# Two PSUM banks for the sums of the values, and two instead of three for the pieces of row maxima, in a causal attention

**Profile.** How to read it: one execution, slowest core, us unless ns; L and a number is a source line. 1 busy time by engine, 2 the same in 40 slices (tenths; PEclk the granted TensorE clock), 3 DMA queues, 4 the chain that set the end, 5 groups by cost and what they waited for, 6 DMA issues and landing times.

```text
span 3086.0 us, 58576 instructions
## 1 busy us (share of the span) xinstructions
PE 2569.6 (83%) x21024; PEld 1445.9 (47%) x21048; DVE 1877.5 (61%) x2799; ACT 1186.9 (38%) x1718; POOL 1339.9 (43%) x873
## 2 busy tenths in 40 slices
PE   6478888888718999998966888888871799999898
PEld 4444555555404555534433355555540355553344
DVE  3558999998693333323535799999968433332353
ACT  1132565565443333322212255656543433332221
POOL 0035888887650000004732488888765100000365
PEclk9589999999858999968987999999986799997799
DMA  4222000000201111113542210000011011111343
GB/s 180 100 69 89 18 12 12 7 2 2 93 17 52 51 51 51 68 55 100 151 126 87 70 32 12 18 7 2 2 63 48 35 52 52 67 51 62 91 128 120
DMA packets 106779, 177.84 MB, mean 58 GB/s; under 512 B 15365, under 2 KB 61446, under 8 KB 104230
## 3 DMA queue, kind: packets, MB, share of 16 engines
q1 hardware_dynamic: 106246, 170.38, 17.0%
q10 hardware_dynamic: 288, 4.19, 0.3%
HBM read 109.39 MB, written 65.01 MB: 57 GB/s over the span
## 4 chain that ended last, share of the span: by engine, by line
PE 49%; POOL 24%; issue 15%; DVE 7%; ACT 2%; DMA 2%; DVEq 1%; POOLq 0%; SPq 0%; ACTq 0%
POOL p_lo L624 19%; PE ps L1603 11%; PE ps L1626 11%; PE ps L1704 4%; PE ps L1707 4%; PE ps L1705 4%; PE ps L1684 2%; PE ps L1683 2%; PE ps L1616 2%; PE ps L1443 1%; PE ps L1583 1%; POOL xf L647 1%; PE ps L1643 1%; PE ps L1381 1%; PE ps L1452 1%
## 5 line engine op out<-in xcount | busy, mean ns | idle before, releaser
L624 POOL TENSOR_TENSOR p_lo<-p 128x1024 f16<-128x1024 f32 (+2 forms) x424 | 776.6, 1854 | 172.6 <-ACT p L776 171.3
L776 ACT ACTIVATE p<-ps 128x1024 f32<-128x1024 f32 (+2 forms) x640 | 569.6, 895 | 334.5 <-PE ps L1516 331.1
L1089 DVE TENSOR_REDUCE row_max<-ps 128x1 f32<-128x512 f32 (+2 forms) x1120 | 609.9, 599 | 75.2 <-PE ps L1455 44.7
L684 POOL TENSOR_TENSOR o_th<-o_th,mu_l 128x512 f32<-128x512 f32 x128 | 195.2, 1551 | 1028.6 <-DMA o_th<-logits_scratch 1028.4
L1452 PE MATMUL ps<-k_stack,q_stack 96*128 96x512 f16 (+3 forms) x1280 | 391.8, 358 | 88.7 <-DVE row_max L1089 67.9
L1516 PE MATMUL ps<-v_stack,p 128*128 128x65 f16 x4352 | 364.7, 197 | 48.5 <-POOL p_lo L624 47.3
L1494 PE MATMUL ps<-q_stack,k_stack 97*128 97x512 f16 (+3 forms) x1280 | 372.8, 362 | 35.9 <-ACT p L776 30.3
L1516 PEld LDWEIGHTS ps<-v_stack,p 128*128 128x128 bf16 x4352 | 315.8, 100 | 106.2 <-POOL p_lo L624 65.2
L1516 PE MATMUL ps<-v_stack,p_lo 128*128 128x65 f16 x4352 | 363.2, 196 | 0.0
L1111 DVE TENSOR_TENSOR p_lo<-p 128x1024 f16<-128x1024 f32 (+1 forms) x216 | 313.7, 1457 | 30.2 <-ACT p L776 30.2
L1626 PE MATMUL ps<-xln_h,o_tl 128*128 128x512 f16 x1024 | 320.2, 379 | 0.1
(11 more groups left out here) (226 smaller groups left out, 4154.6 us busy)
## 6 DMA issues: line engine op xcount, KB each, us to landing
logits_scratch<-l_st SPq DMA_DIRECT2D x64, 512.0 KB, 3.5
o_th<-logits_scratch SPq DMA_DIRECT2D x128, 256.0 KB, 3.2
q_stack<-qk_scratch SPq DMA_DIRECT2D x96, 128.0 KB, 2.9
qk_scratch<-o_tl SPq DMA_DIRECT2D x40, 256.0 KB, 2.2
x_scratch<-xf SPq DMA_DIRECT2D x32, 256.0 KB, 2.0
w_sb<-in_L_ffn_W_dram SPq DMA_DIRECT2D x32, 256.0 KB, 2.9
o_th<-in_L_ffn_W_dram SPq DMA_DIRECT2D x32, 256.0 KB
mu_h<-x_scratch SPq DMA_DIRECT2D x8, 1024.0 KB, 7.9
```

Of the source, the lines that this page charges most:

```text
L624: pool.tensor_tensor(p_lo[:, u % 4, 0:w], p32[:, u % 4, 0:w], p_hi[:, u % 4, 0:w], ALU.subtract).then_inc(lo_pool, 1)
L776: act.activation(p32[:, u % 4, 0:w], scores_of(u, w), ACT.Exp, scale=SM_SCALE).then_inc(exp_done, 1)
L1089: dve.reduce_max(row_max[:, (w // NA + AHEAD) % 2, i, p:p + 1], ps[:, RING_BANK["unit", w], 0:cols], AX.X).then_inc(a_max, 1)
```

**Timings so far.**

- median of 3 runs: 3085.52 us
- lowest, highest: 3085.17, 3087.96 us
- profiled execution, its time: 3087.76 us
- profiled execution, span: 3086.0 us
- TensorE busy in the span: 2569.6 us (83%)
- VectorE busy: 1877.5 us (61%)
- ScalarE busy: 1186.9 us (38%)
- GpSimd busy: 1339.9 us (43%)
- mean granted TensorE clock: 0.894

**Computes.**

```python
def _L0_attn_ref(x, Wq, bq, Wk, bk, Wv, bv, Wo):      # B, T, HID = 2, 2048, 512; H, HKV, D = 16, 4, 32
    q = (x @ Wq + bq).reshape(b, t, H, D)
    k = (x @ Wk + bk).reshape(b, t, HKV, D)
    v = (x @ Wv + bv).reshape(b, t, HKV, D)
    ...
    attn = jnp.einsum('bikgd,bjkd->bkgij', qg, k) * scale
    attn = jnp.where(causal, attn, jnp.finfo(dt).min)
    p = jax.nn.softmax(attn.astype(jnp.float32), axis=-1).astype(dt)
    out = jnp.einsum('bkgij,bjkd->bikgd', p, v).reshape(b, t, H * D)
    return out @ Wo
```

**Change tried.** The sums of the values alternate between banks 4 and 5 by quarter, so the first products of a quarter wait for the evacuation before the last one, and no longer for the last one: the counter `o_evac` starts one higher. The ring of pieces, rows and turns has banks 6 and 7, and an item waits for the item two before it, where it was three.

```diff
-MAX_BANKS = (5, 6, 7)
+MAX_BANKS = (6, 7)
...
-    bank = {item: MAX_BANKS[v % 3] for v, item in enumerate(items)}
-    held = {item: items[v - 3] if v >= 3 else None for v, item in enumerate(items)}
+    bank = {item: MAX_BANKS[v % 2] for v, item in enumerate(items)}
+    held = {item: items[v - 2] if v >= 2 else None for v, item in enumerate(items)}
...
-            act.sem_inc(o_evac, 1)
+            act.sem_inc(o_evac, 2)
...
-                    act.activation(o_un[n % 2][:, 4 * j:4 * j + 4, :], ps[:, 4, 0:4 * VW].rearrange("p (t n) -> p t n", t=4),
+                    act.activation(o_un[n % 2][:, 4 * j:4 * j + 4, :], ps[:, 4 + j % 2, 0:4 * VW].rearrange("p (t n) -> p t n", t=4),
...
-                    dve.wait_ge(o_evac, (b * H + n) * 4 + 5)
+                    dve.wait_ge(o_evac, (b * H + n) * 4 + 6)
...
-                                mm = pe.matmul(ps[:, 4, qt * VW:(qt + 1) * VW], part[:, u % 4, at:at + P], v_stack[:, g, kt, :],
+                                mm = pe.matmul(ps[:, 4 + j % 2, qt * VW:(qt + 1) * VW], part[:, u % 4, at:at + P], v_stack[:, g, kt, :],
```

**Effect.** Slower: a run takes 1.1% more time than it did.

The kernel with the change took 3120.89 us (median of 4 runs, 3118.38 to 3122.28), beside 3085.35 us for the kernel before on the same chip (now the median of 4 runs, one more than above): 35.5 us slower, a ratio of 1.0113 with a 95% interval of 1.0096 to 1.0131.

The account below looks back on a forecast made before the run. It took the coupling between nearly full engines to bound a step in the heads. Zero gain from the sums and 43 us kept of 168 x 0.545 = 92 us made 3128 us, range 3098 to 3172.

Parts of the forecast that it names:

- The alternating sums gain nothing: At a quarter's first products in the heads: no long wait for the 0.38 us evacuation, so gain taken as zero.
- The strongest way to a faster kernel: Evacuation in the path at each of 128 quarters: saves up to 49 us, for 3037 us; chance of faster 0.05.
- Each blocked piece waits one maximum (0.545 us) longer: In the heads, the change adds one row maximum, 0.545 us, to what each blocked piece waits for.
- the 3 steps of 10: Steps with a VectorE low half (1.42 us) before the maxima: 168 of 560, costing 92 us if nothing is caught up.
- What the prediction described: In those 168 steps TensorE stops at the first piece, products come one maximum later, VectorE runs out of pieces once.
- The pieces are all there is to it: The heads' loss was summed from blocked pieces alone, 168 x 0.545 = 92 us before catching up.
- A little under half of 92 us stays: Slack of 12 to 18% on TensorE and GpSimd, 7 to 8% on VectorE, catches up the rest; 43 us stays.

**Why the direction and the size came out, and the place only in part.**

**What the prediction said.** It forecast 3128 us, 43 us slower, within 3098 to 3172; the kernel took 3120.89 us, 35.5 us slower than the 3085.35 us of the kernel before (ratio 1.0113, 1.0096 to 1.0131).

**Main cause.** The ring that holds the pieces of scores for the row maxima lost its third bank, and every item in it now waits for the item two before it. Changing that wait alone, with the banks and the sums left as they were, took 3122.40 us against 3088.03, which is 34.4 us and the whole of the cost. TensorE forms two pieces a step. With three banks it can form both of the next step as soon as VectorE has read the first of this one; with two it can't form the second of the next step until VectorE has read both of this one. Behind a held piece stand, in program order, the products with the values that give the exponential its buffers back. A stretch of the timeline of the kernel with the change (start us, us, engine, line, then the idle before):

```profile
603.32 1.22 DVE L1111 TENSOR_TENSOR p_lo<-p 128x1024 f16<-128x1024 f32 x1
...
604.79 3.53 POOL L624 TENSOR_TENSOR p_lo<-p 128x1024 f16<-128x1024 f32 x2 [2.33 <-ACT p L776]
...
605.62 1.02 DVE L1089 TENSOR_REDUCE row_max<-ps 128x1 f32<-128x512 f32 x2 [0.29 <-PE ps L1452]
...
606.37 0.10 PEld L1452 LDWEIGHTS ps<-k_stack,q_stack 96*128 96x128 f16 x1 [0.50 <-DVE row_max L1089]
606.37 0.67 PE L1452 MATMUL ps<-k_stack,q_stack 96*128 96x512 f16 x2
606.70 0.10 PEld L1452 LDWEIGHTS ps<-k_stack,q_stack 96*128 96x128 f16 x1 [0.23 <-DVE row_max L1089]
...
606.80 1.16 DVE L1089 TENSOR_REDUCE row_max<-ps 128x1 f32<-128x512 f32 x2 [0.15 <-PE ps L1452]
```

VectorE's low half at 603.32 belongs to the step before. At 605.62 VectorE has been idle 0.29 us and takes two maxima with no low half ahead of them, and TensorE's weight loads for the next two pieces wait 0.50 and 0.23 us for them (its matmuls of the scores still run for most of the first wait); then VectorE is idle 0.15 us again. Each waits for the other in turn.

**The alternating sums gain nothing: right.** The prediction took the gain as zero because no wait for an evacuation (0.38 us) showed among the long ones. With the earlier ring waits alone the kernel was no slower than with the whole change (34.4 us against 35.5), so the alternation saved nothing that shows. The trace of the kernel before says the same: over the whole span the products with the values (L1516) waited for these alone, and for no evacuation:

```profile
  POOL p_lo L624: 112.5, 126
  issue: 11.9, 37
  DVE p_lo L1111: 2.1, 5
```

The Trainium skill, PSUM — Partial Sum Buffer, section PSUM bank collisions raise a hardware error, says that accesses of different engines must be guarded by bank (in full, by bank and group of 32 partitions) and not by address. By that rule each sum and each ring item here has a bank to itself, and with all eight in use a bank could only be moved, not added; no run here tests the rule itself. The sum of a quarter fills 260 of a bank's 512 columns.

**The strongest way to a faster kernel, 3037 us if the evacuations were in the path: it did not happen,** for the same reason.

**Each blocked piece waits one maximum (0.545 us) longer, and that costs only in the 3 steps of 10 where VectorE forms a low half before the maxima: half right, and the step that failed.** The wait that was sized did not come. In 450 us of the first batch the waits of the pieces' weight loads for a maximum went from 109 to 217 in number, and from 0.70 to 0.46 us in the mean. And the loss is not confined to those steps. The table sorts what TensorE waited for maxima ahead of the pieces (us, weight loads and matmuls added up, both batches) by whether VectorE had a low half ahead of these maxima.

| kernel | 168 steps behind a low half on VectorE | the other 392 steps |
|---|---|---|
| before | 164.6 | 56.4 |
| with the change | 196.7 | 85.7 |
| pieces alone in two banks, rows and turns in a third | 235.3 | 108.6 |
| VectorE's low halves cut to 64 columns, ring of three banks | 14.9 | 50.1 |
| the same, pieces alone in two banks | 74.9 | 114.8 |
| maxima cut to 64 columns, ring of three banks | 81.7 | 11.8 |
| the same, pieces alone in two banks | 102.2 | 12.3 |

Where the pieces alone lost their bank, 70.8 us of the 123.0 us of new waiting came in the predicted steps, and 52.2 us in the others. What the prediction described is there: in the changed kernel TensorE's weight loads waited at the first piece of a step 186 times instead of 33, and in the steps behind a low half VectorE ran out of pieces 96 times instead of 8 (34.3 us idle instead of 3.7). But TensorE went on waiting at the second piece too (280 times, 187 before), and VectorE's idle time in the other steps grew from 67.5 to 88.8 us.

What the place depends on is shown by two pairs of kernels. With VectorE's low halves cut from 1.46 us to 0.61 us and less, the loss should have shrunk, and it did not: the whole change cost 50.0 us (3029.06 against 2979.10) instead of 35.5, the pieces alone 25 to 27 us instead of 21.7, and they added as much waiting as with whole low halves (124.8 us, 64.9 to 189.7). With each maximum cut from 0.60 to 0.22 us, the pieces' loss of a bank added 21.0 us of waiting, 0.5 us of it outside the steps behind a low half, and cost 7.5 us (3056.65 against 3049.16, intervals overlapping). So the price follows the time of the maxima, in every step, and a low half ahead of them raises it for its own step.

**The pieces are all there is to it: wrong by a third.** The prediction's sum had no term for the rows and turns that share the ring. With pieces in two banks, but rows and turns in a third of their own, the kernel took 3109.73 us. That is 21.7 us more than the kernel before; with all of them in one ring of two it was 34.4 us. So 12.7 us came from the 27 rows and turns of a batch (15 and 12) in the same ring. What TensorE waited for ahead of a turn's transposes, before:

```profile
  DVE w_h L1130: 18.4, 4
  DVE w_h L1133: 2.3, 4
```

and after:

```profile
  DVE row_max L1089: 21.1, 28
  DVE w_h L1130: 18.4, 4
  DVE w_h L1133: 17.2, 10
  issue: 2.3, 4
```

Before, a turn waited only for VectorE's splitting of the outputs (L1130, L1133, 2.6 and 2.7 us each). After, it also waits for the maximum of a piece: 14.2 of the 21.1 us fall on the first turn of each group of heads, whose piece is queued on VectorE behind such a split. And the pieces behind the turn wait in addition for ScalarE's evacuation (26.4 us in the span, none before).

**A little under half of 92 us stays: the number held, by two misses against each other.** The 92 us were 168 low-half steps times one maximum, and no row stood behind the share of them that would stay. Some of the cost of the pieces came in other steps, and a third of the whole cost from a source that was left out. That 43 us came near 35.5 us is luck. What did hold is that slack takes up part of the waiting. TensorE's wait ahead of the products for GpSimd's low halves fell by 48.8 us (112.5 to 63.7), and VectorE's low halves took 34.5 us less in all (313.7 to 279.2), against 50.8 us more idle before its maxima (75.2 to 126.0). How the 35.5 us come out of these can't be added up from the traces, since the waits of the engines overlap.

**What stays open.** Why rows and turns cost more where VectorE's low halves are short (23 to 25 us instead of 12.7) was not tried. Low halves cut to 64 columns still took 0.5 to 0.6 us, about as long as a maximum, so no run shows the ring with nothing but maxima on VectorE. And with short maxima VectorE has more slack, so part of the fall from 21.7 to 7.5 us may be slack and not shorter waits, though the added waiting itself fell from 123.0 to 21.0 us.

**What to carry to other kernels.**

Count a ring's depth in what one step puts into it. With two items a step, a ring of three lets the producer fill the whole next step once the first item of this one has been read, and a ring of two makes it wait for this step's last. That holds in every step, so the price follows the time of the consumer's own operation (0.60 us here). Other work of the consumer ahead of it made the waits in its own steps longer here, but cutting that work did not make the lost bank cheaper. When a third kind of item shares the ring, look at where its reader stands in its own engine's order: 27 of a batch's 587 items carried a third of the cost (12.7 of 34.4 us). And take a buffer from a ring only for a wait that the trace shows.

**What the runs showed of the hardware that I had not expected.**

A low half on VectorE has no fixed time. By the source line of the kernel before, over all its sizes from 128x384 up (minimum, median, maximum in ns):

```profile
L1111 DVE TENSOR_TENSOR p_lo<-p x216: 486/1380/2891, 291.8 to 2285.7; 128x1024 f16<-128x1024 f32 x96, 128x896 f16<-128x896 f32 x12
```

and cut to 64 columns in the kernel with three banks:

```profile
L1111 DVE TENSOR_TENSOR p_lo<-p x216: 155/540/1953, 293.7 to 2178.4; 128x64 f16<-128x64 f32 x108
```

An operation of 64 columns takes 155 ns at best, but 540 in the median and 1953 at most, and what it meets on GpSimd decides which. Of the 216, 60 began while GpSimd ran nothing, and took 155 to 226 ns. The other 156 began while GpSimd ran an instruction on SBUF (152 times a low half, 1.66 us in the mean in this kernel), and every one of them ended 78 to 86 ns after a GpSimd instruction had ended. When the maxima were cut from 0.60 to 0.22 us, VectorE's low halves grew from 1457 to 1916 ns in the mean, 99 us in all, so 389 us less of maxima (609.9 to 220.7) brought the kernel only 40 us. And in the kernel with the change, where GpSimd is idle more (221.1 us ahead of its low halves instead of 172.6), they shrank to 1297 ns. The Trainium skill, SBUF — State Buffer, section SBUF: two separate sides, says that a VectorE operation with two SBUF inputs and a GpSimd operation that reads SBUF share a port pair, which the first to start holds for its whole instruction. The trace agrees: the 64-column operations that began beside a GpSimd instruction all waited for one to end, up to 1953 ns for 155 ns of work. So where one of the two engines idles more, the other's low halves get shorter, which may be part of why the changed kernel lost less than its new waits.
